# Expert first layers as split f32r products with streamed remainders, in a scan, attention and mixture-of-experts kernel

## What was changed

Every first-layer product of the experts (e0_up, e1_w1, e1_w2, e2_l1, e2_l2, e2_l3, e3_down, e3_up) becomes three f32r products of a rounded part and a remainder: high by high, high input by low weights, low input by high weights (`PARTS`); the product of both remainders is left out. So is the gate's product made. The rounded weights stay in SBUF; the remainders are made at the start, written to DRAM, and read back for every unit into one of three buffers `WB`, as are the second-layer weights, which no longer stay in SBUF. Inputs are split per unit: the first layer's by ScalarE and VectorE out of PSUM, those of chained layers by a copy and a subtraction after the gelu. Gelu, tanh and the products after them work on halves (512 columns, one PSUM bank) in place of 1024. The eight PSUM banks form one pool, out of which an item takes one bank or a neighbouring pair. The rows of a unit live in one of five buffers; maxima and scores share three key buffers. Due times are given by unit (`START`) and by kind of work and chunk (`AT`).

```diff
-BUFFERS = {"P2": 3, "P1": 2, "stage": 6, "xnT": 2, "G": 2, "XR": 2, "HA": 1, "HB": 1, ...
-           "Vs": 1, "QKP": 1, "KTs": 1, "QT": 2, "KTM": 2, "KTS": 2, "VL": 2, "PT": 3, ...
-           "XF": 2, "X1": 1, "EA": 1, "EB": 1, "EC": 1, "mx": 1, "MT": 1, "avbank": 1, "GG": 1}
+BUFFERS = {"bank": 8, "stage": 4, "xnT": 2, "U": 5, "G": 1, "XR": 2, "HA": 1, ...
+           "Vs": 1, "QKP": 1, "KTs": 1, "QT": 2, "KT": 3, "VL": 2, "PT": 3, ...
+           "XF": 2, "EF": 2, "EP": 2, "W": 3, "MB": 2, "mx": 1, "MT": 1, "avbank": 1, "GG": 1}
+BANKS = {"P2": 2, "P1": 1}
...
-AT = {"post": 20.0, "prep": -76.2, "max": -34.3, "maxima": 26.0, "score": 42.5, "scores": 9.0, "out": 92.6, "expert": 196.7,
-      "step": 2.3, "fin": -1.2}
-COST = (88.1, 89.9, 95.7, 96.0)
+START = (92.5, 140.3, 200.3, 264.0, 345.3, 424.7, 532.1, 604.1, 733.6, 816.2, 910.8, 998.4, 1088.9, 1180.1, 1281.1, 1371.3)
+AT = {"post": (68.2, 37.9, -29.8, 3.0),
...
+      "l1": (171.6, 197.6, 220.1, 210.9),
...
+    @staticmethod
+    def banks(free, p):
+        if p == "P2":
+            pairs = [i for i in free if i + 1 in free]
+            return [pairs[0], pairs[0] + 1] if pairs else []
+        alone = [i for i in free if i + 1 not in free and i - 1 not in free]
+        return (alone or free)[:1]
...
+    for i, w in enumerate(PIECES):
+        free = [("wsp", PIECES[i - 2])] if i >= 2 else [("wsp", "q"), ("wsp", "k")] if i == 1 else []
+        add("sp", ("wl", w), 0.35, 60.0 + 4 * i, *free, lat=4.0)
+        add("dve", ("wsp", w), 2.0, 60.0 + 4 * i, ("wl", w), take={"W": (("wst", w),)})
+        add("sp", ("wst", w), 0.35, 60.0 + 4 * i, ("wsp", w), lat=3.0)
...
-            add("pe", ("qk", u, s), 1.35, d, ("qhl", u), ("wsp", 0), ("wsp", 1), ("wsp", 2), ...
+            add("pe", ("qk", u, s), 1.35, d, ("qhl", u), *[("wsp", w) for w in (*"qkv", *PIECES)], ...
...
+        def weights(name, h, until):
+            add("sp", ("wr", u, name, h), 0.35, d, ..., lat=4.5, take={"W": (until,)})
...
+        def gelu(name, m=4, split=False):
+            for h in range(m // 2):
+                add("act", ("gel", u, name, h), act(512), d, ("up", u, name, h), mode="gelu")
+            if split:
+                add("act", ("geh", u, name), act(256 * m), d, ("gel", u, name, m // 2 - 1))
+                add("dve", ("gll", u, name), dve(256 * m), d, ("geh", u, name))
...
                 elif kind == "up":
...
                     for m in (2 * h, 2 * h + 1):
+                        c0 = col + 128 * (m - 2 * h)
                         for kc in range(kn):
-                            ins = mm(ps[:, m // 2, 256 * (m % 2):256 * (m % 2) + 256], up[name][:, kc, 128 * m:128 * m + 128],
-                                     src[:, kc, :], kc == 0, kc == kn - 1)
+                            ws = up[name][:, kc, 128 * m:128 * m + 128], lo[:, kc, c0:c0 + 128]
+                            for x, w in PARTS:
+                                ins = mm(ps[:, 256 * (m % 2):256 * (m % 2) + 256], ws[w], src[x][:, kc, :],
+                                         kc + x + w == 0, kc == kn - 1 and x == 1)
```

More of the change, by code:

```diff
@@ L47 @@
 WINDOW, LOW, HIGH = 3.413, 0.38, 0.75
-STAY = {"pe": 14.0, "act": 0}
-AT = {"post": 20.0, "prep": -76.2, "max": -34.3, "maxima": 26.0, "score": 42.5, "scores": 9.0, "out": 92.6, "expert": 196.7,
-      "step": 2.3, "fin": -1.2}
-COST = (88.1, 89.9, 95.7, 96.0)
+STAY = {"pe": 15.8, "act": 1.3}
+START = (92.5, 140.3, 200.3, 264.0, 345.3, 424.7, 532.1, 604.1, 733.6, 816.2, 910.8, 998.4, 1088.9, 1180.1, 1281.1, 1371.3)
+AT = {"post": (68.2, 37.9, -29.8, 3.0),
+      "prep": (-57.0, -59.0, -76.5, -54.5),
+      "value": (-97.2, -37.9, -103.6, -70.6),
+      "key": (-30.0, -58.7, -53.9, -55.4),
+      "query": (-37.3, -49.7, -67.4, -60.7),
+      "max": (-39.3, -37.4, -40.7, -54.7),
+      "maxima": (9.2, 20.3, 30.4, 30.6),
+      "bound": (68.7, 22.1, 58.0, 53.9),
+      "score": (33.2, 43.6, 41.4, 42.4),
+      "scores": (12.1, 12.6, 13.4, 8.8),
+      "av": (10.4, -9.9, -9.2, 11.0),
+      "merge": (8.1, -2.8, 0.7, 4.9),
+      "out": (-73.4, 67.9, -42.8, -32.2),
+      "gate": (19.0, -62.3, 5.1, 11.7),
+      "l1": (171.6, 197.6, 220.1, 210.9),
+      "e0up": (174.4, 204.9, 172.4, 259.8),
+      "l2": (207.7, 242.3, 193.5, 267.4),
+      "e0dn": (283.2, 252.9, 295.7, 81.1),
+      "e1": (229.7, 260.2, 289.8, 274.8),
+      "l3": (237.7, 293.0, 282.9, 250.2),
+      "e3dn": (294.0, 310.3, 235.7, 274.2),
+      "e1dn": (343.8, 330.0, 254.4, 310.5),
+      "l4": (342.9, 271.3, 287.6, 304.0),
+      "e3up": (264.8, 257.1, 253.6, 277.5),
+      "e3out": (260.0, 267.8, 377.9, 346.0),
+      "fin": (343.2, 243.0, 338.8, 321.2)}
 class Plan:
@@ L93, in run @@
                     _, us, due, take, m, lat = self.items[k]
-                    if any(not free[p] for p in take):
+                    if any(not self.banks(free["bank"], p) if p in BANKS else not free[p] for p in take):
                         continue
@@ L133, in run @@
             if not later:
-                raise ValueError(f"stuck at {now}: {ready}")
+                raise ValueError(f"stuck at {now}: {ready} {[k for k, n in holds.items() if n]} {[(k, n) for k, n in self.left.items() if k[0] not in ("sadd", "stanh") and n and k[1] < 2]}")
             now = min(later)
@@ L143, in run @@
                         ready[self.items[f][0]].append(f)
-                for h, p, i in ends[k] if over else ():
+                for h, p, pool, got in ends[k] if over else ():
                     holds[h, p] -= 1
                     if holds[h, p] == 0:
-                        free[p].append(i)
+                        free[pool] += got
         self.transfers = {k for k in self.items if self.items[k][0] == "sp"}
@@ L296, in arrange @@
                     continue
-                take = {"P2": (("mxr", u, i),)}
+                take = {"P2": (("mxr", u, i),), "MB": (("mxr", u, i),)}
                 if i == 0:
@@ L353, in arrange @@
         add("dve", ("gb", u), 3.2, d, ("gex", u), *([("da", u - 4, "e3_out")] if u >= 4 else []))
-        d = d0 + AT["expert"]
+        def weights(name, h, until):
+            add("sp", ("wr", u, name, h), 0.35, d, *([("wr", *prior["wr"])] if "wr" in prior else [("wst", w) for w in PIECES]),
+                *([] if name in UPS else [("wdd", name)]), lat=4.5, take={"W": (until,)})
+            prior["wr"] = (u, name, h)
         def up(name, src, dst, *more, m2=2, take=None):
@@ L359, in up @@
             for h in range(m2):
[L360 to L370, removed]
+                if piece_of(name, h)[0] == (name, h):
+                    weights(name, h, ("up", u, name, h if kn == 4 else m2 - 1))
@@ new lines, in up @@
+                add("pe", ("up", u, name, h), 0.354 * 2 * kn, d, src, ("wr", u, *piece_of(name, h)[0]),
+                    *([("up", u, name, h - 1)] if h else []), *more,
+                    mode="128", take={"P1": ((dst, u, name, h),), **(take or {} if h == 0 else {})}, lat=DRAIN)
+        def gelu(name, m=4, split=False):
[4 more added lines that the diff above has]
+                add("dve", ("gll", u, name), dve(256 * m), d, ("geh", u, name))
@@ L378, in arrange @@
[L378 to L384, removed]
-        up("e2_l3", ("gel", u, "e2_l2"), ("gel", u, "e2_l3"), take={"EA": (("dn", u, "e2_l4"),)})
-        add("act", ("gel", u, "e2_l3"), act(1024), d, ("up", u, "e2_l3", 1), mode="gelu")
@@ L395, in arrange, with pair @@
-        d += AT["step"]
-        down("e3_out", ("gel", u, "e3_up"), "e2_l4")
-        d += AT["fin"]
-        add("sp", ("x1l", u), 0.35, d - 10, ("x1st", u), ("gel", u, "e2_l3"), ("wsp", 0), lat=3.0, take={"X1": (("fin", u),)})
-        add("dve", ("fin", u), 3.98, d, ("da", u, "e3_out"), ("x1l", u))
+        def pair(name, until):
+            return {"EF": (("geh", u, name), ("gll", u, name)), "EP": (until,)}
+        d = d0 + at["l1"]
+        up("e2_l1", ("xfl", u), "gel", *([("dn", u - 1, "e2_l4")] if u else []), take=pair("e2_l1", ("up", u, "e2_l2", 1)))
@@ new lines, in arrange @@
+        gelu("e2_l1", split=True)
+        d = d0 + at["e0up"]
+        up("e0_up", ("xfl", u), "gel", *([("dn", u - 1, "e3_out")] if u else []), take={"EF": (("dn", u, "e0_down"),)})
+        gelu("e0_up")
+        d = d0 + at["l2"]
+        up("e2_l2", ("gll", u, "e2_l1"), "gel", *([("up", u - 1, "e3_up", 1)] if u else []),
+           take=pair("e2_l2", ("up", u, "e2_l3", 1)))
+        gelu("e2_l2", split=True)
+        d = d0 + at["e0dn"]
+        down("e0_down", ("gel", u, "e0_up", 1), None)
@@ new lines, in arrange @@
+        d = d0 + at["e1"]
+        up("e1_w1", ("xfl", u), "si", take={"EF": (("dn", u, "e1_down"),)})
+        up("e1_w2", ("xfl", u), "mu")
+        for h in range(2):
+            add("act", ("th", u, "e1_w1", h), act(512), d, ("up", u, "e1_w1", h))
+            add("dve", ("si", u, "e1_w1", h), dve(512), d, ("th", u, "e1_w1", h))
+            add("dve", ("mu", u, "e1_w2", h), dve(512), d, ("up", u, "e1_w2", h), ("si", u, "e1_w1", h))
```

(91 more changed lines are left out.)

372 lines of the change are left out of this document (198 added, 174 removed).

## The program it belongs to

```python
def recurrence(x):                    # 1024 steps in order
    px = einsum('btc,dc->btd', x, W_state) + b_state
    g = sigmoid(einsum('btc,dc->btd', x, W_gate) + b_gate)
    state = tanh(p_t + state); out_t = g_t * state

def ffn(x):
    h = _rms(x, n1_w)
    q, k = _rms(heads(wq), qn_w), _rms(heads(wk), kn_w); v = heads(wv)
    ao = softmax(causal(q k^T / 4)) v @ wo.T;  ao[:, :, :64] = 0
    x = x + ao
    xf = _rms(x, n2_w)
    wts = top2(softmax(xf @ gate_w.T))
    o0 = _gelu(xf @ e0_up.T) @ e0_down.T
    o1 = silu(xf @ e1_w1.T) * (xf @ e1_w2.T) @ e1_down.T
    o2 = _gelu(_gelu(_gelu(xf @ e2_l1.T) @ e2_l2.T) @ e2_l3.T) @ e2_l4.T
    o3 = _gelu(_gelu(xf @ e3_down.T) @ e3_up.T) @ e3_out.T
    moe = wts[:, 0:1]*o0 + wts[:, 1:2]*o1 + wts[:, 2:3]*o2 + wts[:, 3:4]*o3;  moe[:, :64] = 0
    return x + moe

x = x + _layernorm(recurrence(_layernorm(x)))
x = x + _layernorm(ffn(_layernorm(x)))
```

## Where the time went without the edit

| what | value |
| --- | --- |
| time, median of 3 runs (range) | 1735.47 us (1727.22 to 1735.70) |
| the profiled execution | 1730.03 us, span 1728.3 us |
| chain that ended last: all of TensorE, its matmul line L895 | 64%, 60% of the span |
| TensorE busy in 300-500, 500-700, 700-900, 900-1100 us | 190.78, 178.08, 186.70, 186.40 us of 200 each |
| TensorE busy in 1100-1300, 1300-1500, 1500-1650 us | 186.58, 186.31 of 200, 136.72 of 150 us |
| TensorE busy in 100-300 us, granted clock there | 147.43 of 200 us, 0.73 |
| TensorE's wait for ScalarE's exp (L851) | 28.8 us in 42 waits |
| TensorE's wait for the maxima on VectorE (mx of L1317) | 22.3 us in 47 waits |
| transfers | 168.46 MB, mean 97 GB/s; 31.5% of the 16 engines' time |

### One profiled run, no edit

One profiled execution on the slowest core, in us unless ns is written; L12 is line 12 of the kernel. 1 busy time (PEld: TensorE's weight loads), 2 busy tenths in 40 slices (PEclk: granted clock), 3 DMA queues, 4 the chain that ended last, 5 costly groups with the idle time before them and its releaser, 6 DMA issues.

```text
span 1728.3 us, 30218 instructions
## 1 busy us (share of the span) xinstructions
PE 1524.5 (88%) x11168; PEld 1150.9 (67%) x11168; DVE 1010.8 (58%) x2748; ACT 841.7 (49%) x1854; POOL 272.3 (16%) x1114
## 2 busy tenths in 40 slices
PE   6925898999989798999989899998989989898995
PEld 2414687889866585867748577685856748576685
DVE  7646476425788547876593865637567474561131
ACT  1445465556556656566343525435264452624530
POOL 2333222222322222322010100001000000000000
PEclk9956599899989899998999899899999999999998
DMA  9413424310443423252241514325153260521200
GB/s 309 122 55 99 127 67 131 103 40 26 123 146 108 120 72 111 62 147 67 86 141 50 149 37 119 98 64 168 31 156 105 82 188 16 177 75 39 64 13 7
DMA packets 160452, 168.46 MB, mean 97 GB/s; under 512 B 29744, under 2 KB 122928, under 8 KB 160048
## 3 DMA queue, kind: packets, MB, share of 16 engines
q1 hardware_dynamic: 160304, 166.52, 31.5%
HBM read 129.32 MB, written 36.90 MB: 96 GB/s over the span
## 4 chain that ended last, share of the span: by engine, by line
PE 64%; DVE 16%; ACT 7%; DMA 4%; issue 4%; SPq 3%; POOL 2%; ACTq 0%; DVEq 0%; POOLq 0%
PE PS L895 60%; DVE mx L1317 5%; ACT work L851 2%; DMA KTM<-ktd 2%; DVE mxb L1317 2%; PE PS L972 2%; PE PS L898 2%; POOL AD L1514 2%; ACT PX L773 2%; DMA KTS<-ktd 1%; SPq L612 1%; DVE st L1152 1%; DVE rst L1139 1%; DVE rst L1133 1%; DMA ktd<-KTs 0%
## 5 line engine op out<-in xcount | busy, mean ns | idle before, releaser
L851 ACT ACTIVATE work<-PS 128x1024 f32<-128x1024 f32 (+1 forms) x312 | 285.9, 959 | 148.3 <-PE PS L895 147.4
L773 ACT ACTIVATE PX<-AD 128x8 f32<-128x8 f32 x1023 | 219.8, 215 | 250.7 <-POOL AD L1514 250.7
L1514 POOL TENSOR_TENSOR AD<-PX 128x8 f32<-128x8 f32 x1023 | 224.3, 219 | 592.1 <-ACT PX L773 569.6
L1317 DVE TENSOR_REDUCE mx<-PS 128x2 f32<-128x1024 f32 (+3 forms) x256 | 256.2, 1020 | 87.1 <-PE PS L895 86.2
L895 PE MATMUL PS<-work,u_e_l 128*128 128x256 f32 x1280 | 299.4, 389 | 2.7 <-ACT work L881 1.8
L895 PE MATMUL PS<-work,vlx 128*32 128x256 f32 (+2 forms) x2816 | 247.2, 401 | 29.7 <-ACT work L851 18.7
L895 PEld LDWEIGHTS PS<-work,u_e_l 128*128 128x128 f32 x1280 | 245.0, 195 | 37.3 <-ACT work L881 2.0
L895 PE MATMUL PS<-KTM,QT 64*128 64x512 f32 (+3 forms) x768 | 165.7, 458 | 49.1 <-DVE mx L1317 15.4
L1443 DVE SCALAR_TENSOR_TENSOR U<-PS,wts,U 128x192 f32<-128x192 f32 x128 | 47.5, 412 | 243.0 <-PE PS L895 242.8
L881 ACT ACTIVATE work<-PS 128x1024 f32<-128x1024 f32 (+1 forms) x96 | 91.4, 952 | 201.4 <-PE PS L895 200.7
L895 PEld LDWEIGHTS PS<-work,vlx 128*32 128x32 f32 (+1 forms) x2816 | 94.7, 121 | 128.5 <-issue 77.5
(11 more groups left out here) (157 smaller groups left out, 1897.9 us busy)
## 6 DMA issues: line engine op xcount, KB each, us to landing
KTS<-ktd SPq DMA_DIRECT2D x64, 512.0 KB, 4.2
KTM<-ktd SPq DMA_DIRECT2D x48, 512.0 KB, 4.9
ktd<-KTs SPq DMA_DIRECT2D x128, 128.0 KB, 2.2
KTM<-ktd SPq DMA_DIRECT2D x32, 384.0 KB, 3.9
KTS<-ktd SPq DMA_DIRECT2D x32, 256.0 KB, 3.8
vd<-Vs SPq DMA_DIRECT2D x64, 83.0 KB, 3.3
vlx<-vd SPq DMA_DIRECT2D x16, 332.0 KB, 4.5
U<-in_L_attn_x SPq DMA_DIRECT2D x8, 512.0 KB, 6.7
```

The lines of the kernel that those rows point to most:

```text
L773: eng.activation(cur, AD[n % 2], ACT.Tanh).then_inc(of(*key), 1)
L851: eng.activation(pt[:, :, :, q0:L], two("sc", *a).rearrange("p a (l q) -> p a l q", l=2)[:, :, :, q0:L], ACT.Exp).then_inc(of(*key), 1)
L1317: eng.tensor_reduce(o, two("mxm", *a)[:, :, 0:w], AX, ALU.max, negate=True).then_inc(of(*key), 1)
L1514: eng.tensor_tensor(AD[n % 2], PX[c % 2][:, :, :, t], PX[(n - 1) // L % 2][:, :, :, (n - 1) % L], ALU.add).then_inc(of(*key), 1)
```

## Timing with the edit

The kernel now needs 6.2% less time.

The changed kernel took 1624.01 us (median of 4 runs, 1620.46 to 1627.90), the kernel before 1731.35 us beside it (1723.97 to 1735.70); the ratio is 0.9385, 95% interval 0.9337 to 0.9432. The profiled execution has a span of 1624.9 us, 103.4 us less than the 1728.3 us before.

The account below looks back on a forecast made before the run. The prediction took TensorE to bound the kernel: 1735 - 122 (products) + 15 (start and end) + 10 (load waits) - 20 (pool) = 1618 us, and 1634 with 1 us a unit for latencies less hidden; range 1585 to 1695.

Parts of the forecast that it names:

- TensorE bounds the kernel: Whole kernel: TensorE busy 1524.5 of 1728.3 us, and 89 to 95% of every stretch from 300 to 1650 us.
- A matmul costs 0.125 us, 122 us saved: Experts' first layers: 3648 f32r matmuls at 0.125 us, 456 us, replace 2432 f32 instructions of 578.1 us; 122 us saved.
- Start and end cost 15 us: Splitting ten weight pieces before the first q/k products, and gelu, copy, subtraction between chained layers: 15 us together.
- ScalarE and VectorE take the extra copies and subtractions without holding TensorE up: Extra work of some 40 us on ScalarE and 65 on VectorE, busy 49% and 58%, mostly hides.
- The added traffic costs 10 us of waits: Per-unit loads of remainders and second-layer weights: about 103 MB more, three buffers just keep pace, 10 us of waits.
- The danger named: Loads landing in 9 us or more stall TensorE 0.65 us per transfer, 146 us: about 1760 us; slower given 0.09.
- The pool returns 20 us: Shared PSUM pool returns 20 us of TensorE's 28.8 us waiting for ScalarE and 22.3 us for the maxima.
- Less TensorE work hides other latencies less, 16 us: Every unit: with less TensorE work to hide other latencies, 1 us a unit more, taking 1618 to 1634 us.

## Review

### Why the prediction was right

The forecast was 1634 us, 101 under the 1735 it started from; measured were 1624 against 1731, 107 less. The main cause is that the experts' first-layer products take TensorE less time as three f32r matmuls than as two f32 instructions: 0.355 against 0.431 us a product at full clock. That form alone, put into the kernel before (the same product three times, without remainders, splitting or added loads), took it from 1728 to 1664 us; taken alone out of the changed kernel, it brought 1709 us in place of 1624. The other 40 us come from the rest of the change, of which the pool of PSUM banks and the due times help only together.

The path was right: TensorE sets the time, and the cheaper product frees it. That the sum came so close is in part luck, as errors of its terms cancelled.

- **TensorE bounds the kernel, so its time counts nearly in full: right in an order fitted to the new product.** Put back to f32 in the changed kernel, the product cost 93.6 us of busy time and 85 us of time. In the old order only 64 of the 98.8 us of busy time that it saved came through.
- **A matmul costs 0.125 us, 122 us saved: too much saved.** In the trace a first-layer matmul took 0.118 us at full clock and about 0.133 us over all, so about 94 us were saved. Of the two measures that the prediction put its 0.125 between, the lower, 0.114 us, came from matmuls with 64 rows of weights and pulled it too low; the upper, 0.145 us, came from short runs of matmuls with 128 rows. The f32 instruction shows the same distance between full clock and whole span: 0.215 us at full clock, 0.238 over the span. The Trainium skill (TensorE: Matmul & The Clock Gate, Back-to-back issue gap) has 262 cycles between two isolated matmuls of 256 columns, an estimate of 0.109 us at 2.4 GHz. The trace of the changed kernel, where each matmul has a weight load of its own, has 0.118 us.
- **Start and end cost 15 us: too little.** TensorE's idle time grew by 20.7 us in the first 300 us. There it waits 9.4 us longer for the first unit's gated output of the recurrence. Some 5 us of that are the recurrence itself, whose adds on GpSimd are held up while VectorE splits the ten weight pieces (0.32 in place of 0.22 us an add from 60 to 115 us), a price that no term had. What the rest of the 20.7 us is was not separated. In the last 125 us, where gelu, copy and subtraction now stand between chained layers, TensorE is idle 32.1 us, in the last 125 us before it was 25.1. So 28 us in place of 15.
- **ScalarE and VectorE take the extra copies and subtractions without holding TensorE up: right in the main.** VectorE gained 82 us (65 forecast), ScalarE 146 in place of 40: 44 of copies and 103 of 80 more loads of function tables, which the prediction had not counted. TensorE waited 6.1 us for the new subtractions. ScalarE's share of the chain that ended last went from 7% to 14%, and table loads on that chain from 9.7 to 39.7 us, so they are not free; what they cost was not tried.
- **The added traffic costs 10 us of waits: right as far as it was measured.** TensorE waited 7.7 us for these loads, and cutting them to an eighth gave 11 us, which is within the noise. The danger named, loads that land in 9 us, did not come: 3.9 us for 512 KB at 171 GB/s.
- **The pool returns 20 us: the size came out, the reason did not.** Waits for exp and maxima fell by 18.8 us, but the pool does not do that by itself. Put into the kernel with the old due times (f32r products in both), it cost 35 us and raised these two waits from 53.1 to 59.1 us; the old due times in the changed kernel cost 128 us. The two work only together, and the prediction named the due times in no term.
- **Less TensorE work hides other latencies less, 16 us: too little for the product alone, and made good by the new order.** With the product alone TensorE was idle 33 us more, 26 of them between the first 300 and the last 125 us. In the changed kernel it is idle 11.6 us less there than before the change, the waits for the new loads and the gain at exp and maxima included.
- **What no term had.** The other matmuls became cheaper as well: TensorE's busy time without the first layers went from 946 to about 921 us, and the granted clock over the span from 0.918 to 0.935. By the clock's ratio alone, 946 us become 929. It does not come from the new product: with the f32 product put back, TensorE was busy 26 us less than before the change, at a clock of 0.939.

Measured on the span the sum is -94 for the products, -25 for the other matmuls, +21 at the start, +7 at the end and -12 in the middle: 103 us less. The prediction's 28 us too much for the products and the 25 us that it did not have nearly cancelled, and so did the 13 us too little for start and end and the 18 us too much in the middle, where its terms for loads, pool and hiding add up to 6 us more and 12 us less came.

### What to carry to other kernels

Price a new form of matmul by the distance between starts in a run of like matmuls at a known granted clock, not by a busy-time row, and never add the rows of forms that alternate. When a cheaper instruction goes into a kernel whose order was fitted to the old cost, part of the gain can return as waits until the order is fitted anew; here it was a third (64 of 99 us came through). Compare the ends of two kernels over equal lengths counted back from the last instruction: by fixed times the end here seemed to cost nothing, and it cost 7 us. Parts of a fitted schedule can't be priced by undoing one: both undoings here cost more (128 and 151 us) than the whole change brings (107).

### What the runs showed of the hardware

- More idle time of TensorE went with a lower granted clock. Six kernels with f32r products ran 12384 matmuls each: the changed one idled 219.9 us at a mean granted clock of 0.935 and was busy 1405.0, with small loads 208.1, 0.938 and 1401.3; the kernel before with the products alone 236.7, 0.921 and 1425.7, and with the pool added 253.3, 0.895 and 1449.9; the changed one with fixed banks 278.2, 0.894 and 1492.3, and with the old due times 281.1, 0.885 and 1475.1. With the old due times 70 of the 131 us of longer span were busy time. The amount of idle time does not fix the clock by itself: the two kernels with f32 products both idled 204 us, the one before the change at 0.918, the changed one with f32 products at 0.939. How the idle time lies may matter; no run tried it.
- The granted clock has two levels (1.2 and 2.4 GHz), and it fell where TensorE had been idle: 0.59 from 100 to 200 us in the changed kernel, where it was busy 47.3 of 100 us, and 1.00 from 300 to 500 us, where it was busy 185.5 of 200. The Trainium skill (TensorE: Matmul & The Clock Gate, What's actually happening) describes this gate as throttled by default and released by activity. The trace agrees on the release; the start does not show the default, with 1.00 in the first 20 us, of which TensorE was busy 6.8.
- An f32 instruction of 256 columns took 0.215 us at full clock and a product needs two; an f32r one took 0.118 us. Three f32r matmuls are therefore 18% cheaper than one f32 product.
- A load of ScalarE's function tables took 1.283 us. 150 of them in place of 70, on an engine busy 61%, left TensorE's waits for exp lower than before (17.5 us against 28.8), but 39.7 us of them stand on the chain that ended last, in place of 9.7.
- An add of the recurrence on GpSimd (median 0.20 us) that starts while VectorE subtracts two SBUF operands of 128x1024 (1.23 us) ends with that subtraction: four such adds from 72 to 86 us took 0.87 to 0.94 us and ended 0.05 to 0.06 us behind it.
- Raising the mean traffic from 97 to 171 GB/s left the landing of a 512 KB load about where it was (keys: 4.2 and 4.9 us before, 4.4 after; the new loads of remainders: 3.8 to 3.9).
